# Output projection and norm of tokens 256 to 511 placed in the last 12 attention steps

## The chip, the cores and the metric

The kernel runs on all 8 cores of one Trainium2 chip. Each core computes a quarter of one of the two sequences and talks to no other core. The metric is the device time of the slowest core in microseconds (us).

A core has TensorE (PE: matrix products, weight loads shown as PEld), VectorE (DVE), ScalarE (ACT), GpSimd (POOL) and SyncE (SP, which issues the DMAs here). Each works through its own list of instructions in order and waits on semaphores for the others.

## The reference

An adapter layer (not touched by the change) is followed by one transformer block with a gate:

```python
h = layernorm(x, gamma1, beta1)
Q, K, V = h @ Wq + bq, h @ Wk + bk, h @ Wv + bv            # 16 heads of 32
attn = softmax(where(causal, Q @ K.T / sqrt(32), -inf))
ctx = attn @ V
x1 = x + ctx @ Wo + bo
h2 = layernorm(x1, gamma2, beta2)
ff = gelu(h2 @ W1 + b1) @ W2 + b2
x2 = x1 + ff
return x + g * (x2 - x)
```

Shapes: 2 sequences of 2048 tokens, width 512, MLP width 2048, all float32.

## The kernel before

A core owns 512 query tokens, in four tiles of 128 (tiles 0 to 3; "right" is tiles 2 and 3, tokens 256 to 511, "left" is tiles 0 and 1). `KD` = 4 is the number of 128-wide pieces of the width of 512. A float32 product is made of three passes: each operand is split into a rounded high part and a low rest (`_hi`, `_lo`), and `product3` (L57 to L59) issues high x high, low x high and high x low.

The program has three stages, and each is an `nc.Block()` with one list of instructions for each engine: `project` (adapter and Q, K, V), `attend`, `mlp`.

`attend` goes through blocks of work (head group, token range): groups 0 to 2 whole, then group 3 right (block 3, 16 steps), then group 3 left (block 4, 8 steps). A step (b, k) handles 128 keys. PE's list of a step is: the scores of the step (L1723), the causal term (`hide`, L1734), then `weigh` of the step two earlier: values into `ps_o` (L1751) and sums into `ps_sum` (L1763). ACT makes the exponentials (`probs`, L1596). Between these, PE computes score maxima for the next block into the two banks `ps_m` (L109, L1697), and DVE reduces them. The last maxima belong to block 4 and are finished in step (3, 11). When a block ends, its context is divided by the sums: ACT copies `ps_o` to `o_sb` (L1583), DVE turns and inverts the sums (`sum_t`, `rec`, `rec_b`, L1664 to L1669), POOL multiplies and splits (`cx`, `ct_hi`, `ct_lo`, L1537 to L1541; semaphore `ct_split`). Wo's high and low parts (`wo_hi`, `wo_lo`) and x + bo (`x1`, printed as `x`) are prepared during blocks 2 and 3.

`mlp` opens with the division of block 4 (DVE L2037 to L2041, POOL L1944 to L1948). PE projects tile after tile (`project_out`, into `ps_acc`), in the order 2, 3, 0, 1. For each tile, `statistics` (DVE: x1 = projection + x1 at L2047, variance L2049 to L2053), `inverse_std` (POOL, `rstd`, L1957), `norm_of` (DVE, `shift`, L2024) and `normalise` (ACT, `nrm`, L1982) make the norm. Two tiles at a time are then transposed by PE (`transposes`, L2123), scaled by gamma and beta (`affine` on ACT gives `h_hi`, L1992; `h_whole` on DVE, L2033) and split (`h_lo`: right half on POOL L1966, left half on DVE L2070). `hidden(f)` is the product with W1 for 128 hidden units, `output(f)` the one with W2. `keep_streaming` issues products whose result nobody reads (L2129). POOL then turns to `w_lo` (L1953), the low parts of the later weights, each of which follows ACT's `w_hi` (L1978).

PE's list in `mlp` before reads:

```python
            project_out(2)
            project_out(3)
            pe.wait_ge(ct_split, DIVIDED)
            project_out(0)
            project_out(1, range(0, KD // 2))
            transposes(1)
            project_out(1, range(KD // 2, KD))
            keep_streaming(ps_h[1], 8)
            pe.wait_ge(low_right, 2)
            hidden(0, halves_of[1])
            transposes(0)
            hidden(1, halves_of[1])
            keep_streaming(late.ps_o, 7)
            pe.wait_ge(low_left, 2)
            hidden(0, LEFT)
```

## Time and profile before

| | us |
|---|---|
| median of 3 runs | 475.16 |
| runs | 472.71, 475.16, 475.51 |
| the profiled execution | 472.46 |
| its span, slowest core (core 0) | 470.7 |
| spans of the 8 cores | 462.2 to 470.7 |
| PE busy | 438.1 (93%) |
| DVE busy | 285.9 (61%) |
| ACT busy | 209.4 (44%) |
| POOL busy | 231.4 (49%) |
| mean granted PE clock, core 0 / core 3 | 0.982 / 0.993 |

The profiled execution's own time is 472.46 us; its span from the first to the last instruction is 470.7 us. Times in the rows count from the start of the span. A row of a timeline is one instruction or a run of like ones: start, duration, engine, line, names written and read, count, and in brackets the engine's idle time ahead of it and what ended it. The ends of matrix products are modelled, so that consecutive ones overlap in the rows; their starts are what to read. A row of a window is a stretch of time, its length, the busy time (and count) of PE, PEld, DVE, ACT and POOL, then PEclk, the DMA engines' busy share and GB/s. PEclk is the granted clock of PE as a share of full speed (2.4 GHz).

### The profile page before, as it was taken

How to read it: one execution, taken by the hardware profiler on the slowest of the kernel's cores; microseconds unless marked ns; L12 is line 12 of the kernel's file. 1: busy time of each engine (PE TensorE's matmuls, PEld its weight loads, DVE VectorE, ACT ScalarE, POOL GpSimd, SP SyncE). 2: the span in 40 equal slices, each digit the busy share in tenths (PEclk: the TensorE clock that was granted, in tenths of full speed). 3: DMA queues.
4: the chain of work that ended last, by engine and by line, in shares of the span. 5: the costliest groups of instructions: out<-in, count | busy, mean ns of one | idle time of the engine just before them, and what ended most of it. 6: DMA issues, size and time to landing. Idle time of an engine off the chain costs nothing. (4 is left out here: it accounts for less than half of the span.)

```text
span 470.7 us, 7967 instructions; the slowest of 8 cores (462.2 to 470.7 us)
## 1 busy us (share of the span) xinstructions
PE 438.1 (93%) x2990; PEld 323.6 (69%) x2990; DVE 285.9 (61%) x551; ACT 209.4 (44%) x399; POOL 231.4 (49%) x302
## 2 busy tenths in 40 slices
PE   8788989999979997899999999999999889999996
PEld 7656867887858885544654565566678768888884
DVE  4589977949633885577586755556204577733533
ACT  3348358194654640344354438536642462332210
POOL 1299887959752220165134805736612566545500
PEclk9899999999999999799999999999999899999999
DMA  6991267271299689813348266004005234321003
GB/s 164 325 289 41 87 173 173 76 203 47 80 183 186 166 202 248 182 25 68 70 101 191 69 136 143 16 3 113 4 1 143 86 98 109 106 72 42 0 1 91
DMA packets 36042, 53.12 MB, mean 113 GB/s; under 512 B 3344, under 2 KB 13712, under 8 KB 36000
## 3 DMA queue, kind: packets, MB, share of 16 engines
q1 hardware_dynamic: 35648, 52.22, 43.3%
q8 instruction: 24, 0.39, 0.3%
q10 hardware_dynamic: 322, 0.31, 0.2%
q14 instruction: 16, 0.13, 0.1%
q0 software_dynamic: 32, 0.07, 0.0%
HBM read 39.68 MB, written 12.19 MB: 110 GB/s over the span
## 5 line engine op out<-in xcount | busy, mean ns | idle before, releaser
L1596 ACT ACTIVATE probs<-ps_s 128x512 f32<-128x512 f32 (+9 forms) x172 | 76.5, 510 | 99.3 <-PE ps_s L1734 95.0
L1723 PEld LDWEIGHTS ps_s<-q_stack,k_stack 98*128 98x128 f32 x288 | 47.3, 191 | 26.1 <-ACT probs L1596 20.4
L1723 PE MATMUL ps_s<-q_stack,k_stack 98*128 98x256 f32 (+15 forms) x288 | 64.2, 316 | 0.4 <-ACT probs L1596 0.4
L1631 DVE TENSOR_REDUCE mpart<-ps_m 128x1 f32<-128x512 f32 x72 | 47.6, 688 | 25.7 <-PE ps_m L109 25.6
L1953 POOL TENSOR_TENSOR w_lo<-w_stage,w_hi 128x512 fp32r<-128x512 f32 x28 | 42.3, 1535 | 31.6 <-ACT w_hi L1978 31.6
L109 PE MATMUL ps_m<-k_stack,q_stack 96*128 96x512 f32 x120 | 53.4, 453 | 3.9 <-DVE mpart L1634 1.8
L1567 POOL TENSOR_TENSOR pair<-probs 128x480 f32<-128x480 f32 (+3 forms) x48 | 46.9, 1005 | 3.8 <-ACT probs L1596 3.8
L1634 DVE CUSTOM_DVE_ANT_0 junk_b<-ps_m,mask_keys 128x512 bf16<-128x512 f32 x48 | 32.4, 690 | 25.1 <-PE ps_m L109 24.4
L1751 PE MATMUL ps_o<-probs,v_all 128*32 128x256 f32 (+15 forms) x576 | 44.2, 379 | 1.1 <-ACT o_sb L1583 1.1
L1563 POOL COPY pair<-probs 128x128 f32<-128x128 f32 x12 | 3.5, 291 | 76.4 <-ACT probs L1596 52.8
L109 PEld LDWEIGHTS ps_m<-k_stack,q_stack 96*128 96x128 f32 x120 | 22.8, 192 | 22.7 <-DVE mpart L1631 13.8
L2077 DVE CAST act_hi<-act_f 128x512 fp32r<-128x512 f32 x16 | 8.3, 519 | 40.5 <-ACT act_f L2013 40.5
L2013 ACT ACTIVATE act_f<-ps_h,col_c 128x512 f32<-128x512 f32 x16 | 11.0, 685 | 48.0 <-PE ps_h L59 48.0
L57 PE MATMUL ps_main<-ht_hi,wk_hi 128*128 128x512 f32 x64 | 26.4, 412 | 3.2 <-POOL ht_lo L529 3.2
L686 ACT ACTIVATE nrm<-xn,shift_a,rstd_a 128x512 f32<-128x512 f32 x16 | 13.0, 810 | 34.8 <-POOL shift_a L525 34.8
L529 POOL TENSOR_TENSOR ht_lo<-htf,ht_hi 128x512 fp32r<-128x512 f32 x16 | 21.0, 1311 | 12.0 <-ACT ht_hi L701 12.0
L57 PE MATMUL ps_main<-wv_hi,ht_hi 128*128 128x512 f32 x64 | 25.8, 403 | 1.0 <-POOL ht_lo L529 1.0
L59 PE MATMUL ps_main<-ht_hi,wk_lo 128*128 128x512 f32 x64 | 25.7, 402 | 0.0
L58 PE MATMUL ps_main<-ht_lo,wk_hi 128*128 128x512 f32 x64 | 25.7, 402 | 0.0
L57 PE MATMUL ps_acc<-w_hi,act_hi 128*128 128x512 f32 x64 | 25.0, 391 | 0.5 <-DVE act_lo L2079 0.5
L59 PE MATMUL ps_main<-wv_hi,ht_lo 128*128 128x512 f32 x64 | 25.3, 395 | 0.0
L58 PE MATMUL ps_main<-wv_lo,ht_hi 128*128 128x512 f32 x64 | 25.2, 394 | 0.0
(253 smaller groups left out, 1050.5 us busy)
## 6 DMA issues: line engine op xcount, KB each, us to landing
k_stack<-k_scratch SPq DMA_DIRECT2D x48, 256.0 KB, 5.4
k_scratch<-qk_out SPq DMA_DIRECT2D x16, 512.0 KB, 7.0
...
```

What stands on the lines that cost most here:

```text
L57: pe.matmul(out, left[0], right[0], start=start, stop=False)
L58: pe.matmul(out, left[0], right[1], start=False, stop=False)
L59: return pe.matmul(out, left[1], right[0], start=False, stop=stop)
L109: return pe.matmul(ps, q_stack[0:KROWS, h, q * P:(q + 1) * P], k_stack[0:KROWS, c, h, :], start=True, stop=True)
L529: pool.tensor_tensor(hts[m % 2][1][:, :, tile_of(t)], in_parts(htf[t % 2][:, :]), hts[m % 2][0][:, :, tile_of(t)].bitcast(F32), ALU.subtra ...
L1567: pool.tensor_tensor(pair[:, h, offset(n):end], first[:, h, offset(n):end], second[:, h, offset(n):end], ALU.add).then_inc(pair_added, 1)
L1596: nc.scalar.activation(probs[n % PROBS][:, h:h + together, off:end], scored.rearrange("p (h t) -> p h t", h=together), ACT.Exp, scale=SCAL ...
L1631: nc.vector.tensor_reduce(out, ps[:, :], AX.X, ALU.max).then_inc(unit_free, 1)
L1634: nc.vector.tensor_tensor_reduce(junk[:, i % RING, :], ps[:, :], mask[:, :], 1.0, LOWEST, ALU.add, ALU.max, out).then_inc(unit_free, 1)
L1723: mm = pe.matmul(ps_s[s % SCORE_BANKS][:, at:at + end - off], ks[g % 2][0:MROWS, k // CT, h, k % CT * P:(k % CT + 1) * P], qs[g % 3][0:MRO ...
L1751: mm = pe.matmul(ps_o[h * DH:(h + 1) * DH, off:end], v_all[:, k, g * P + h * DH:g * P + (h + 1) * DH], probs[n % PROBS][:, h, off:end], st ...
L1953: pool.tensor_tensor(halves(n)[1], staged(n), halves(n)[0].bitcast(F32), ALU.subtract).then_inc(w_split, 1)
```

## The change

Tiles 2 and 3 are projected inside `attend`. Each of their eight groups of three products (tile t, piece k) gets a place behind a step of blocks 3 and 4, and the sums stand in the two `ps_m` banks, which no maxima use any more. Their statistics and normalisation stand at the end of the attention's lists of DVE, POOL and ACT. `mlp` opens on PE with the transposes of tiles 2 and 3 and projects tiles 0 and 1 only. The right half's `h_lo` moves from POOL to DVE. The load of `col` and the constant `half` move to `attend`. The PSUM names of `mlp` are laid out anew.

```diff
+    LAST_B = NB - 1
+    early_tiles = [2, 3]
+    early_at = dict(zip([(LAST_B - 1, 12), (LAST_B - 1, 13), (LAST_B - 1, 14), (LAST_B - 1, 15), (LAST_B, 1), (LAST_B, 3)],
+                        [(t, k) for t in early_tiles for k in range(KD - 1)]))
...
@@ attend, block.sync @@
                     sp.wait_ge(pv_done, last_step[b - 1] + 1)
+                    sp.dma_start(late.col[:, :], cols).then_inc(late.col_loaded, 16)
                     sp.dma_start(late.bo[:, :], rows[:, R_BO, :]).then_inc(bo_loaded, 16)
@@ attend, block.gpsimd, at its end @@
+            pool.wait_ge(late.half_made, 1)
+            for i, t in enumerate(early_tiles):
+                inverse_std(pool, late, t, i)
@@ attend, block.scalar @@
+                if n == len(steps) - 2:
+                    normalise_late(nc, act, late, early_tiles[0], 0)
+            normalise_late(nc, act, late, early_tiles[1], 1)
@@ attend, block.vector, at its end @@
+            for i, t in enumerate(early_tiles):
+                statistics(nc, dve, late, t, i, ps_m[i][:, :])
+                norm_shift(nc, dve, late, t, i)
@@ attend, block.tensor @@
+            def project_early(t, k):
+                if (t, k) == (early_tiles[0], 0):
+                    pe.wait_ge(unit_free, len(units))
+                    pe.wait_ge(wo_split, KD)
+                    pe.wait_ge(ct_split, last_block[KD - 2] + 1)
+                if (t, k) == (early_tiles[0], KD - 1):
+                    pe.wait_ge(ct_split, LAST_B)
+                last = product3(pe, ps_m[early_tiles.index(t)][:, :], [c[:, k, t * P:(t + 1) * P] for c in cts],
+                                [w[:, k, :] for w in wos], k == 0, k == KD - 1)
+                if k == KD - 1:
+                    last.then_inc(late.projected, 1)
...
                 for u in rest:
                     unit(u)
+                if steps[n] in early_at:
+                    project_early(*early_at[steps[n]])
+                if steps[n] == (LAST_B, LAG + 2):
+                    for t in early_tiles:
+                        project_early(t, KD - 1)
@@ mlp, block.gpsimd @@
-            inverse_std(2)
-            inverse_std(3)
-            inverse_std(0)
-            for i in range(2):
-                k = slice(2 * i, 2 * i + 2)
-                pool.wait_ge(ht_hi, KD)
-                pool.wait_ge(htf_done, KD)
-                pool.tensor_tensor(hts[1][:, k, halves_of[1]], htf[1][:, k, :], hts[0][:, k, halves_of[1]].bitcast(F32),
-                                   ALU.subtract).then_inc(low_right, 1)
-            inverse_std(1)
+            for t in (0, 1):
+                inverse_std(pool, late, t, place[t])
@@ mlp, block.scalar @@
-            act.wait_ge(col_loaded, 16)
-            normalise(2)
-            normalise(3)
             affine(1)
-            normalise(0)
+            normalise_late(nc, act, late, 0, place[0])
             piece_hi(KD)
-            normalise(1)
+            normalise_late(nc, act, late, 1, place[1])
@@ mlp, block.vector @@
-            statistics(2)
-            norm_of(2)
-            statistics(3)
-            norm_of(3)
-            dve.wait_ge(col_loaded, 16)
-            statistics(0)
             h_whole(1)
-            norm_of(0)
-            statistics(1)
-            norm_of(1)
+            h_low(1, halves_of[1], low_right)
+            for t in (0, 1):
+                statistics(nc, dve, late, t, place[t], ps_p[t][:, :])
+                norm_shift(nc, dve, late, t, place[t])
             h_whole(0)
...
+            h_low(0, LEFT, low_left)
@@ mlp, block.tensor @@
-            project_out(2)
-            project_out(3)
+            transposes(1)
+            project_out(0, range(KD - 1))
+            project_out(1, range(1))
             pe.wait_ge(ct_split, DIVIDED)
-            project_out(0)
-            project_out(1, range(0, KD // 2))
-            transposes(1)
-            project_out(1, range(KD // 2, KD))
-            keep_streaming(ps_h[1], 8)
+            project_out(0, range(KD - 1, KD))
+            project_out(1, range(1, KD))
             pe.wait_ge(low_right, 2)
             hidden(0, halves_of[1])
+            hidden(1, halves_of[1])
+            keep_streaming(ps_acc[2], 2)
             transposes(0)
-            hidden(1, halves_of[1])
-            keep_streaming(late.ps_o, 7)
+            keep_streaming(ps_acc[2], 14)
             pe.wait_ge(low_left, 2)
```

The new functions `statistics`, `inverse_std`, `norm_shift` and `normalise_late` hold the same instructions as the old local ones.

PE in the changed kernel, step (4, 4) and the first scores of step (4, 5); `L1772` are scores, `L1783` the causal term, `L1800` values, `L1812` sums:

```order
L1772 MATMUL ps_s<-q_stack,k_stack 128x128 x4
L1783 MATMUL ps_s<-causal,ident_h 128x32 x4
L1800 MATMUL ps_o<-probs,v_all 32x192 x4
L1812 MATMUL ps_sum<-probs,ones 32x192 x4
L57 MATMUL ps_m<-wo_hi,ct_hi 128x512
L58 MATMUL ps_m<-wo_lo,ct_hi 128x512
L59 MATMUL ps_m<-wo_hi,ct_lo 128x512
L57 MATMUL ps_m<-wo_hi,ct_hi 128x512
L58 MATMUL ps_m<-wo_lo,ct_hi 128x512
L59 MATMUL ps_m<-wo_hi,ct_lo 128x512
L1772 MATMUL ps_s<-q_stack,k_stack 128x96 x4
```

The six products into `ps_m` are new there, the last group of tile 2 and that of tile 3; before, the scores of step (4, 5) followed the sums at once. The other six groups stand one each behind steps (3, 12) to (3, 15), (4, 1) and (4, 3).

ACT at the seam of `attend` and `mlp`, before (the two branches are the seam):

```order
L1596 ACTIVATE probs<-ps_s 128x4x64
L1596 ACTIVATE probs<-ps_s 128x4x32
L1409 UNCONDITIONAL_BRANCH
L1972 UNCONDITIONAL_BRANCH
L1995 ACTIVATE o_sb<-ps_o 128x256
L1982 ACTIVATE nrm_c<-x_2412,shift_c,rstd_c 128x512 x2
L1992 ACTIVATE h_hi<-ps_o,col_c 128x256 x2
L1992 ACTIVATE h_hi<-ps_sum,col_c 128x256 x2
```

ACT at the same place in the changed kernel:

```order
L1639 ACTIVATE probs<-ps_s 128x4x64
L129 ACTIVATE nrm_c<-x_2412,shift_c,rstd_c 128x512
L1639 ACTIVATE probs<-ps_s 128x4x32
L129 ACTIVATE nrm_c<-x_2412,shift_c,rstd_c 128x512
L1446 UNCONDITIONAL_BRANCH
L2009 UNCONDITIONAL_BRANCH
L2027 ACTIVATE o_sb<-ps_o 128x256
L2024 ACTIVATE h_hi<-ps_h,col_c 128x256 x4
L129 ACTIVATE nrm_c<-x_2412,shift_c,rstd_c 128x512
```

Tile 2's normalisation stands ahead of the last exponential, tile 3's is ACT's last instruction of `attend`, and the copy to `o_sb` stands behind both.

DVE in the changed kernel from the seam on:

```order
L1446 UNCONDITIONAL_BRANCH
L2048 UNCONDITIONAL_BRANCH
L2060 STREAM_TRANSPOSE sum_t<-ps_sum 128x256
L2062 RECIPROCAL rec<-sum_t 128x8
L2064 STREAM_TRANSPOSE rec_b<-rec 128x256
L2056 TENSOR_SCALAR h_whole_5220<-ps_h,col_c 128x256 x4
L2072 TENSOR_TENSOR h_lo<-h_whole_5220,h_hi 128x2x256 x2
L104 TENSOR_TENSOR x_2412<-ps_acc,x_2412 128x512
L106 BN_STATS stats_c<-x_2412 128x6
L108 BN_AGGR mean_var_c<-stats_c 128x2
L110 TENSOR_SCALAR veps_c<-mean_var_c 128x1
L122 SCALAR_TENSOR_TENSOR shift_c<-mean_var_c,rstd_c 128x1
```

`h_whole` and `h_lo` of the right half stand ahead of the statistics of tiles 0 and 1; before, four `statistics` stood there, with `h_whole` behind the third, and this `h_lo` was POOL's.

## Rows read from the trace of the kernel before

**Rows 1.** The head of the page.

```profile
span 470.7 us, 7967 instructions; the slowest of 8 cores (462.2 to 470.7 us)
```

**Rows 2.** Timeline of ACT, last exponential (columns explained above).

```profile
354.62 0.28 ACT L1596 ACTIVATE probs<-ps_s 128x128 f32<-128x128 f32 x1 [0.86 <-PE ps_s L1734]
```

**Rows 3.** Timeline of PE, steps (4, 0) to (4, 7) of the attention.

```profile
347.08 0.64 PE L1751 MATMUL ps_o<-probs,v_all 128*32 128x256 f32 x8 [0.41 <-ACT o_sb L1583]
...
351.18 0.65 PE L1723 MATMUL ps_s<-q_stack,k_stack 98*128 98x96 f32 x4
...
355.10 0.25 PE L1763 MATMUL ps_sum<-probs,ones 128*32 128x32 f32 x8
```

**Rows 4.** Timeline of PE, opening of the MLP.

```profile
355.73 0.47 PE L57 MATMUL ps_acc<-wo_hi,ct_hi 128*128 128x512 f32 x1 [0.39 <-PEq L1409]
...
365.36 0.60 PE L2123 MATMUL ps_o<-ident,nrm_c 128*128 128x128 f32 x4
...
371.48 0.39 PE L57 MATMUL ps_h<-h_hi,w_first_hi 128*128 128x256 f32 x1 [1.88 <-POOL h_lo L1966]
...
374.10 1.77 PE L2123 MATMUL ps_acc<-ident,nrm_c 128*128 128x128 f32 x8 [0.22 <-ACT nrm_c L1982]
375.63 0.36 PE L57 MATMUL ps_h<-h_hi,w_first_hi 128*128 128x256 f32 x1
...
377.14 1.78 PE L2129 MATMUL ps_o<-ct_hi 128*128 128x512 f32 x7
380.49 0.38 PE L57 MATMUL ps_h<-h_hi,w_first_hi 128*128 128x256 f32 x1 [1.56 <-DVE h_lo L2070]
```

**Rows 5.** Timeline of DVE, opening of the MLP.

```profile
355.73 0.45 DVE L2037 STREAM_TRANSPOSE sum_t<-ps_sum 128x256 f32<-128x256 f32 x1 [8.55 <-PEq L1409]
...
356.45 0.45 DVE L2041 STREAM_TRANSPOSE rec_b<-rec 128x256 f32<-128x256 f32 x1
358.75 0.69 DVE L2047 TENSOR_TENSOR x<-ps_acc,x 128x512 f32<-128x512 f32 x1 [1.85 <-PE ps_acc L59]
...
361.27 0.16 DVE L2024 SCALAR_TENSOR_TENSOR shift_c<-mean_var_c,rstd_c 128x1 f32<-128x1 f32 x1 [0.69 <-POOL rstd_c L1957]
361.47 0.69 DVE L2047 TENSOR_TENSOR x<-ps_acc,x 128x512 f32<-128x512 f32 x1
```

**Rows 6.** Timeline of POOL, last attention steps and opening of the MLP.

```profile
348.67 0.74 POOL L1541 TENSOR_TENSOR ct_lo<-cx,ct_hi 128x256 fp32r<-128x256 f32 x1
...
358.32 0.76 POOL L1948 TENSOR_TENSOR ct_lo<-cx,ct_hi 128x256 fp32r<-128x256 f32 x1
...
371.89 1.29 POOL L1953 TENSOR_TENSOR w_lo<-w_stage,w_hi 128x512 fp32r<-128x512 f32 x1
...
378.56 3.01 POOL L1953 TENSOR_TENSOR w_lo<-w_stage,w_hi 128x512 fp32r<-128x512 f32 x2 [2.65 <-ACT w_hi L1978]
```

**Rows 7.** Timeline of ACT, opening of the MLP.

```profile
364.16 0.82 ACT L1982 ACTIVATE nrm_c<-x,shift_c,rstd_c 128x512 f32<-128x512 f32 x1 [1.82 <-DVE shift_c L2024]
366.43 1.02 ACT L1992 ACTIVATE h_hi<-ps_o,col_c 128x256 fp32r<-128x256 f32 x2 [1.46 <-PE ps_sum L2123]
...
373.23 0.81 ACT L1982 ACTIVATE nrm_c<-x,shift_c,rstd_c 128x512 f32<-128x512 f32 x1 [3.31 <-DVE shift_c L2024]
```

**Rows 8.** Tiles shift_c and h_lo: count, ns of one (min/median/max), first and last start.

```profile
L2024 DVE SCALAR_TENSOR_TENSOR shift_c<-mean_var_c,rstd_c x4: 150/160/1232, 361.3 to 372.0; 128x1 f32<-128x1 f32 x4
...
L2070 DVE TENSOR_TENSOR h_lo<-h_whole,h_hi x2: 692/1222/1753, 378.1 to 378.7; 128x512 fp32r<-128x512 f32 x2
```

**Rows 9.** Windows on cores 0 and 4; timeline of PE, core 4.

```profile
372.00:376.00 4.00, 3.78 (x21) 3.49 (x21) 1.29 (x2) 1.42 (x3) 2.44 (x2) 0.57 0.21 66
...
371.20:375.20 4.00, 3.06 (x27) 2.86 (x26) 1.90 (x3) 1.99 (x4) 2.54 (x3) 1.00 0.21 70
...
373.41 1.09 PE L2123 MATMUL ps_acc<-ident,nrm_c 128*128 128x128 f32 x8 [0.94 <-ACT nrm_c L1982]
...
379.12 0.39 PE L57 MATMUL ps_h<-h_hi,w_first_hi 128*128 128x256 f32 x1 [1.57 <-DVE h_lo L2070]
```

More of the change, by code:

```diff
@@ L98, with statistics, inverse_std, norm_shift @@
 SCALE = float(1.0 / DH ** 0.5)
+def statistics(nc, dve, late, t, place, projected_in):
+    dve.wait_ge(late.projected, place + 1)
+    nc.vector.tensor_tensor(late.x1[:, t, :], projected_in, late.x1[:, t, :], ALU.add).then_inc(late.x1_done, 1)
+    dve.wait_ge(late.x1_done, place + 1)
+    nc.vector.bn_stats(late.stats[:, t, :], late.x1[:, t, :]).then_inc(late.stats_done, 1)
+    dve.wait_ge(late.stats_done, place + 1)
+    nc.vector.bn_aggr(late.mean_var[:, t, :], late.stats[:, t, :]).then_inc(late.aggr_done, 1)
+    dve.wait_ge(late.aggr_done, place + 1)
+    nc.vector.tensor_scalar(late.veps[:, t:t + 1], late.mean_var[:, t, 1:2], EPS, None, ALU.add).then_inc(late.veps_done, 1)
+def inverse_std(pool, late, t, place):
+    pool.wait_ge(late.veps_done, place + 1)
+    pool.tensor_tensor(late.rstd[:, t:t + 1], late.veps[:, t:t + 1], late.half[:, t:t + 1], ALU.pow).then_inc(late.rstd_done, 1)
+def norm_shift(nc, dve, late, t, place):
+    dve.wait_ge(late.rstd_done, place + 1)
+    nc.vector.scalar_tensor_tensor(out=late.shift[:, t:t + 1], in0=late.mean_var[:, t, 0:1], scalar=-1.0,
+                                   in1=late.rstd[:, t:t + 1], op0=ALU.mult, op1=ALU.mult).then_inc(late.shift_done, 1)
+def normalise_late(nc, act, late, t, place):
+    act.wait_ge(late.shift_done, place + 1)
+    nc.scalar.activation(late.nrm[:, t, :], late.x1[:, t, :], ACT.Identity, scale=late.rstd[:, t:t + 1],
+                         bias=late.shift[:, t:t + 1]).then_inc(late.nrm_done, 1)
 def max_units(b, g, lo, hi):
@@ L1311, in _, with attend @@
             keep_streaming(10)
-def attend(nc, k_s, q_s, x0_s, wo, rows, w1, v_all, cts, wos, sh, late):
+def attend(nc, k_s, q_s, x0_s, wo, cols, rows, w1, v_all, cts, wos, sh, late):
     QT = OWN // P
@@ L1526, in _ @@
             sp.wait_ge(x0_loaded, 16 * KD)
+            sp.wait_ge(late.col_loaded, 16)
         @block.gpsimd
@@ L1568, in add_pair @@
                                        ALU.add).then_inc(pair_added, 1)
+            pool.memset(late.half[:, :], -0.5).then_inc(late.half_made, 1)
             for n, (b, k) in enumerate(steps):
@@ L1811, in mlp @@
         stage = sb("w_stage", [P, STAGES, D])
-        col = sb("col_c", [P, COLS])
+        col = late.col
         gb2 = sb("gb2", [P, D])
@@ L1815, in mlp @@
         ident = sh.ident
-        half = sb("half_c", [P, TT])
         htf = [over(f"h2_whole{i}", [P, KD, 2 * P], sh.ks_at[1] + RING * D * 4 + i * KD * 2 * P * 4) for i in range(2)]
         x1 = late.x1
-        nrm = over("nrm_c", [P, TT, D], sh.ks_at[0] + TT * D * 4)
+        nrm = late.nrm
         hts = [over(f"h2_{half}", [P, KD, OWN], sh.ks_at[0] + (2 + i) * KD * OWN * 4, F32R)
@@ L1939, in _ @@
         def _(pool):
-            pool.memset(half[:, :], -0.5).then_inc(half_made, 1)
-            pool.wait_ge(half_made, 1)
             pool.wait_ge(rec_turned, DIVIDED)
@@ L1978, in piece_hi @@
                 nc.scalar.activation(halves(n)[0], staged(n), ACT.Copy).then_inc(w_hi, 1)
-            def normalise(t):
-                act.wait_ge(shift_done, place[t] + 1)
-                nc.scalar.activation(nrm[:, t, :], x1[:, t, :], ACT.Identity, scale=rstd[:, t:t + 1],
-                                     bias=shift[:, t:t + 1]).then_inc(nrm_done, 1)
             def affine(pair):
@@ L2116, in transposes @@
                 pe.wait_ge(nrm_done, 2 * turn_of[pair] + 2)
-                if pair:
+                if not pair:
                     pe.wait_ge(o_taken, DIVIDED)
@@ L2220, in program @@
             late.cx = ctx.enter_context(nc.sbuf_tensor("cx", [P, OWN], F32))
+            late.nrm = nc.alloc_sbuf_tensor_at("nrm_c", [P, CHUNKS, D], F32, offset=sh.ks_at[0] + CHUNKS * D * 4)
+            late.col = ctx.enter_context(nc.sbuf_tensor("col_c", [P, COLS], F32))
+            late.stats = ctx.enter_context(nc.sbuf_tensor("stats_c", [P, CHUNKS, 6], F32))
+            late.mean_var = ctx.enter_context(nc.sbuf_tensor("mean_var_c", [P, CHUNKS, 2], F32))
+            late.veps = ctx.enter_context(nc.sbuf_tensor("veps_c", [P, CHUNKS], F32))
+            late.rstd = ctx.enter_context(nc.sbuf_tensor("rstd_c", [P, CHUNKS], F32))
+            late.shift = ctx.enter_context(nc.sbuf_tensor("shift_c", [P, CHUNKS], F32))
+            late.half = ctx.enter_context(nc.sbuf_tensor("half_c", [P, CHUNKS], F32))
             late.ps_o = ctx.enter_context(nc.psum_tensor("ps_o", [P, OWN], F32))
@@ L2229, in program @@
             late.ct_split = ctx.enter_context(nc.semaphore("ct_split"))
-            attend(nc, k_s, q_s, x0_s, wo, rows, w1, v_all, cts, wos, sh, late)
+            late.half_made = ctx.enter_context(nc.semaphore("half_made_c"))
+            late.col_loaded = ctx.enter_context(nc.semaphore("col_loaded_c"))
+            late.projected = ctx.enter_context(nc.semaphore("projected"))
+            late.x1_done = ctx.enter_context(nc.semaphore("x1_done"))
+            late.stats_done = ctx.enter_context(nc.semaphore("stats_done_c"))
+            late.aggr_done = ctx.enter_context(nc.semaphore("aggr_done_c"))
+            late.veps_done = ctx.enter_context(nc.semaphore("veps_done_c"))
+            late.rstd_done = ctx.enter_context(nc.semaphore("rstd_done_c"))
+            late.shift_done = ctx.enter_context(nc.semaphore("shift_done_c"))
+            late.nrm_done = ctx.enter_context(nc.semaphore("nrm_done_c"))
+            attend(nc, k_s, q_s, x0_s, wo, cols, rows, w1, v_all, cts, wos, sh, late)
             mlp(nc, v_all, cts, wos, cols, rows, gates, w1, w2, out, sh, late)
```

52 lines of the change are left out of this document (11 added, 41 removed).

## The prediction

> **What bounds the kernel now.** I read the views in this order: the page's head, the timeline of TensorE (PE) over the last attention steps and the opening of the MLP, the timelines of DVE, POOL and ACT there, then the same stretch on another core.
>
> The slowest core's span is 470.7 us [rows 1]. In the last attention steps PE is the pace: ACT sits idle 0.86 us before an exponential, released by PE [rows 2], and PE's only idle time is 0.41 us, where step (4, 0)'s values wait for `o_sb` [rows 3]. PE's last attention product ends at 355.35 (355.10 + 0.25). PE and DVE then both start the MLP at 355.73, though DVE had been done for 8.55 us [rows 3 to 5]: **the block's end is a barrier**, which opens 0.38 us after the last engine's last instruction. I call its opening T0; before, T0 = 355.73.
>
> In the opening PE issues 42 projection products in 9.63 us, 0.229 each (355.73 to 365.36) [rows 4]. Later it streams dummies and still idles twice: 1.88 us for POOL's `h_lo`, 1.56 for DVE's [rows 4]. The second wait ends one chain: norm of tile 1, transposes, affine, `h_lo`. Behind it stands the first product of `hidden(0, LEFT)`, at 380.49. I call its start E; from there on nothing is changed. Before, E is T0 + 24.76. The question is what T0 and E - T0 become.
>
> **1. Products inserted into the attention.** Eight groups of three come in. At 0.229 a product, a group is 0.69 us, and since PE is the pace it lengthens its step by that. Bounds: a transpose, little more than a weight load, costs 1.09 / 8 = 0.14 us [rows 9]; a group costs 0.83 if its first load shows, 0.55 if its wide products hide the load of the scores behind it. I take 0.69, for both happen once in a group. Six groups stand ahead of step (4, 4)'s end; the one behind step (4, 1) also covers the 0.41 us wait for `o_sb`, which goes. Step (4, 5), which began at 351.18 [rows 3], would begin, were it not for the last two groups, at 351.18 + 6 x 0.69 - 0.41 = 354.91.
>
> The new wait there, `ct_split >= 4`, is met: POOL's `ct_lo` ended at 349.41 (348.67 + 0.74) [rows 6]. The four groups ahead of its releaser move it to 352.2, 2.7 us before it is asked for. That distance is the cover; without it PE would stand with three attention steps queued behind it. `unit_free` and `wo_split` are older still.
>
> **2. Norm of tiles 2 and 3.** DVE's first addition started 3.02 us behind the first of twelve products (358.75 - 355.73), 0.27 behind their 2.75. So it can now start at 354.91 + 0.69 + 0.27 = 355.87. From there to the end of the second normalisation (364.16 + 0.82) took 6.23 us through DVE, POOL, DVE and ACT [rows 5, 7]. I keep that: it ends at 362.10. PE's attention work ends at 355.35 + 8 x 0.69 - 0.41 = 360.46. ACT has tile 2's normalisation ahead of its last exponential; `shift` is there 2.7 us behind 355.87, at 358.6, and with 0.82 us for it the exponential starts about when its scores arrive. A few tenths late would be hidden too, since the norm ends 1.6 us behind PE.
>
> **So the barrier now waits for tile 3's norm and not for PE**: T0 = 362.10 + 0.38 = 362.48, 6.75 later. The 5.5 us of projection (24 x 0.229) left the MLP, but T0 pays more than that.
>
> **3. From T0 to E in the new order.** Times are counted from T0.
> - DVE's divide steps end at 1.17 (356.90 - 355.73) [rows 5]. PE's eight transposes come first; their reader followed their start by 1.07 (366.43 - 365.36) [rows 4, 7]. Four `h_whole` beside four `h_hi`, 2.05 us: done at 3.3.
> - The right half's `h_lo` moves from POOL to DVE. DVE's own two took 0.69 and 1.75 [rows 8], the second beside POOL's `w_lo` from 378.56 [rows 6]. Here POOL has ended `ct_lo` at 3.35 (359.08 - 355.73) and has nothing to do. Bounds 1.4 and 3.5 us for two; I take 1.4. Done at 4.8.
> - PE: transposes to 0.8, twelve products to 3.55, `ct_split` at 3.35, tile 0 readable at 4.5, tile 1 at 6.5: both in time for DVE, the first by 0.3 only. The 24 products of `hidden` on the right at 0.126 (375.63 to 377.14 for twelve [rows 4]) and two dummies end at 9.8.
> - `statistics(0)` starts at 4.83; the next tile's addition follows by 2.72 (361.47 - 358.75), at 7.55; its `shift` is due 2.52 later (361.27 - 358.75), at 10.07 [rows 5].
> - Tile 1's `shift` took 1.23 us where the others took 0.16 [rows 8], and POOL went on just ahead of it with `w_lo`, 371.89 to 373.18 [rows 6]. The two still follow one another so, with `w_hi` ready, so I keep 1.23: normalisation from 11.3.
> - From that start to E: 380.49 - 373.23 = 7.26 [rows 4, 7]. The 14 dummies behind the transposes fit into it (1.77 + 14 x 0.229, some 5 of the 6.4 left). E = T0 + 18.56.
>
> At `shift` and the second `h_lo` the rows show DVE held until POOL's instruction ends. The Trainium skill (SBUF — State Buffer, section SBUF: two separate sides) states an exclusive lock on a shared port pair, held for the whole instruction, for a DVE operation with two SBUF inputs against a GpSimd one that reads SBUF; the trace agrees. By that rule `h_lo` on DVE costs 1.4 us while POOL is idle; by the mean of DVE's two passes, 1.22, the sum would be 1.0 higher.
>
> **Sum.** New E = 362.48 + 18.56 = 381.04 against 380.49: **+0.6 us**. The barrier is 6.75 later, the opening 6.20 shorter. The weight loads start 6.8 later, but their first reader stands some 8 behind T0. `col`'s load moves ahead of `bo`'s on SP's queue, during the attention, where POOL reads `bo` late. I cost both at nothing; the covers are these distances, and beyond them each costs its excess.
>
> The profiled execution took 472.46 us, below the median of 475.16. The sum on it is 473.0; on the median it is **475.8**, my forecast. About 1% (4.75 us) is what a measurement here can tell from no change.
>
> **Rivals.**
> - **The clock falls behind the barrier** (slower). PE would idle 2.0 us ahead of T0 and some 2.3 ahead of the second transposes. Before, it idled 1.88, and core 0's clock then stood at 0.57 for 4 us, which is near the lower of the two levels, 1.2 GHz; core 4 had the same gap and stayed at 1.00 [rows 9]. That cost core 0 0.7 us (transposes to E 6.39 against 5.71) [rows 4, 9], and my 7.26 holds it. A fall right behind T0 takes 0.43 x 4 = 1.7 us of PE's work: tile 0 is readable at 6.2, the DVE chain slips by 1.4, and the time is 477.2. It decides from tile 0 later than 4.8 behind T0. The Trainium skill (TensorE: Matmul & The Clock Gate, section What's actually happening) says the gate follows how busy the engine has been recently; by that rule the longer gaps make it likelier.
> - **No collision and no fall** (faster). `shift` goes ahead of `w_lo`, 1.07 less, and the clock stays up, 0.7 less: -1.2, 474.0. Against it: the order of the two is unchanged.
> - **The inserted groups are hidden** in idle time that PE's modelled ends don't show: T0 up to 4.1 earlier, -3.5, 471.7. Against it: ACT's waits for PE in each step.
> - **The opening hardly shortens** because DVE and POOL collide at the moved `h_lo` too: 2.1 more, +2.7, 477.9. Against it: POOL's only work there ends at 3.35.
>
> **Chances.** Forecast case 0.50, by itself -0.3 to +1.5 for the group's price; clock 0.22; no collision 0.13; hidden groups 0.08; collision at `h_lo` 0.07. The slowest of eight cores decides, and their spans, 462.2 to 470.7, differ by earlier stalls that have nothing to do with this, so I widen by what the runs shown spread (2.8 us). Low: 474.0 less two thirds of that, 472; high: 477.2 plus the same, 479. Faster by over 1% needs hidden groups and low draws: 0.08; slower by over 1%: 0.06; within it 0.86.
>
> **What would show it.** Right: the inserted products run without a wait at step (4, 4); ACT's normalisation of tile 3 is the last instruction before the MLP; its first `h_lo` pair on DVE takes 0.69 each; tile 1's `shift` takes 1.2; E stands about 18.6 behind T0. Wrong: engines that start the MLP before tile 3's norm ends, a group well under 0.55 us, or a later wait of PE for weights.

## The result and the profile after

The changed kernel's median is 479.71 us over 21 runs (472.78 to 516.12), beside 475.15 us over 21 runs of the kernel before (469.22 to 479.60). The ratio is 1.0072, 95% interval 1.0039 to 1.0105: 3.4 us slower, between 1.9 and 5.0, within the 1% that counts as no change. It leaves out the runs in which one die's clock was lowered for long stretches, of which the changed kernel's held more; so it is not the ratio of the two medians. On the kernel before's median it gives 478.6 us, against a forecast of 475.8 and a range of 472 to 479.

The profiled execution took 476.45 us. This is the head of its page:

```profile
span 474.6 us, 7968 instructions; the slowest of 8 cores (466.2 to 474.6 us)
```

It answers to [rows 1], 470.7 us. To find the 3.9 us between them I cut both traces at three marks that both kernels have: a small transposition of the last maxima ahead of the last attention group (the anchor), the block's end T0, and E, the first product of `hidden(0, LEFT)`. The anchor's row, in the kernel before (core 0) and in the changed one (core 2):

```profile
337.11 0.27 PE L1697 MATMUL ps_m<-ident,mcol 128*16 128x128 f32 x1
```

```profile
339.70 0.28 PE L1746 MATMUL ps_m<-ident,mcol 128*16 128x128 f32 x1
```

A span is printed to 0.1 us, so a time from E to the end is good to 0.05.

| mark | before, core 0 | after, core 2 | before, 8 cores | after, 8 cores |
|---|---|---|---|---|
| anchor from the start | 337.11 | 339.70 | 328.95 to 337.27 | 331.61 to 339.70 |
| anchor to T0 | 18.62 | 25.31 | 18.62 to 18.63 | 25.31 |
| T0 to E | 24.76 | 17.74 | 24.07 to 24.76 | 17.40 to 18.25 |
| E to the end | 90.21 | 91.85 | 90.11 to 90.21 | 91.85 to 91.95 |

Read the last two columns first. Ahead of the anchor the two kernels have the same instructions on PE, DVE and ACT (on POOL one constant is new), and cores of one execution differ there by 8 us. Behind it they agree to under 1 us, and from E to the end to 0.1, and so small effects can be read. From the anchor to E the best cores took 42.69 us before and 42.71 after. **From E to the end all eight cores took 1.7 us more.**

TensorE (PE), core 2 of the changed kernel, from the first of the two inserted groups behind step (4, 4) to E. The columns are start and length in us, engine, line, operation, tiles and shapes, count, and in brackets the idle time ahead with what ended it.

```profile
357.54 0.50 PE L57 MATMUL ps_m<-wo_hi,ct_hi 128*128 128x512 f32 x1
...
358.35 0.40 PE L57 MATMUL ps_m<-wo_hi,ct_hi 128*128 128x512 f32 x1
...
359.05 0.55 PE L1772 MATMUL ps_s<-q_stack,k_stack 98*128 98x96 f32 x4
...
362.87 0.25 PE L1812 MATMUL ps_sum<-probs,ones 128*32 128x32 f32 x8
365.01 1.06 PE L2133 MATMUL ps_h<-ident,nrm_c 128*128 128x128 f32 x8 [1.89 <-PEq L1446]
...
374.23 0.63 PE L2139 MATMUL ps_acc<-ct_hi 128*128 128x512 f32 x2
376.69 0.66 PE L2133 MATMUL ps_o<-ident,nrm_c 128*128 128x128 f32 x4 [1.82 <-ACT nrm_c L129]
...
377.76 4.83 PE L2139 MATMUL ps_acc<-ct_hi 128*128 128x512 f32 x14
...
382.75 0.39 PE L57 MATMUL ps_h<-h_hi,w_first_hi 128*128 128x256 f32 x1 [0.17 <-DVE h_lo L2072]
```

The groups that wait for `ct_split >= 4` begin with no idle time and take 357.54 to 359.05, 0.75 each. PE's attention work ends at 363.12, then it idles 1.89 us, released by its sequencer: the block's end. DVE, ACT and POOL on the same core say for whom it waited:

```profile
358.55 0.69 DVE L104 TENSOR_TENSOR x<-ps_m,x 128x512 f32<-128x512 f32 x1 [5.94 <-PE ps_m L59]
...
361.21 0.69 DVE L104 TENSOR_TENSOR x<-ps_m,x 128x512 f32<-128x512 f32 x1
...
363.69 0.16 DVE L122 SCALAR_TENSOR_TENSOR shift_c<-mean_var_c,rstd_c 128x1 f32<-128x1 f32 x1 [0.66 <-POOL rstd_c L116]
365.01 0.45 DVE L2060 STREAM_TRANSPOSE sum_t<-ps_sum 128x256 f32<-128x256 f32 x1 [1.16 <-PEq L1446]
...
368.27 1.29 DVE L2072 TENSOR_TENSOR h_lo<-h_whole,h_hi 128x512 fp32r<-128x512 f32 x2
369.52 0.69 DVE L104 TENSOR_TENSOR x<-ps_acc,x 128x512 f32<-128x512 f32 x1
...
372.01 0.16 DVE L122 SCALAR_TENSOR_TENSOR shift_c<-mean_var_c,rstd_c 128x1 f32<-128x1 f32 x1 [0.66 <-POOL rstd_c L116]
...
374.57 1.21 DVE L122 SCALAR_TENSOR_TENSOR shift_c<-mean_var_c,rstd_c 128x1 f32<-128x1 f32 x1 [0.66 <-POOL rstd_c L116]
```

```profile
361.44 0.80 ACT L129 ACTIVATE nrm_c<-x,shift_c,rstd_c 128x512 f32<-128x512 f32 x1
362.40 0.28 ACT L1639 ACTIVATE probs<-ps_s 128x128 f32<-128x128 f32 x1 [0.16 <-PE ps_s L1783]
363.89 0.81 ACT L129 ACTIVATE nrm_c<-x,shift_c,rstd_c 128x512 f32<-128x512 f32 x1 [1.22 <-DVE shift_c L122]
...
375.82 0.81 ACT L129 ACTIVATE nrm_c<-x,shift_c,rstd_c 128x512 f32<-128x512 f32 x1 [2.27 <-DVE shift_c L122]
```

```profile
354.09 0.73 POOL L1580 TENSOR_TENSOR ct_lo<-cx,ct_hi 128x256 fp32r<-128x256 f32 x1
...
374.51 1.26 POOL L2002 TENSOR_TENSOR w_lo<-w_stage,w_hi 128x512 fp32r<-128x512 f32 x1
```

ACT's normalisation of tile 3 ends at 364.70, last of all, and T0 follows 0.31 behind. In the opening DVE's two `h_lo` take 1.29 us together, and the second tile's `shift` 1.21, starting 0.06 behind POOL's `w_lo`.

Last, one window of the MLP, 40 us in which PE was never idle: first the kernel before on core 0, then the changed one on core 2. Columns: window, its length, busy time with the number of instructions of PE, its weight loads, DVE, ACT and POOL, the granted clock, the DMA engines' share, GB/s.

```profile
400.00:440.00 40.00, 40.00 (x178) 33.14 (x177) 16.75 (x19) 12.10 (x21) 18.33 (x13) 1.00 0.22 65
```

```profile
400.00:440.00 40.00, 40.00 (x174) 32.36 (x173) 17.90 (x20) 11.06 (x19) 20.26 (x14) 1.00 0.21 66
```

Same time, full clock in both, 174 products for 178. The mean distance between the starts of two 128x512 products, over all of them behind E, is 226.8 ns before and 231.9 after, on each of the eight cores (the expectations below have 226.7 and 231.7 for it). The MLP behind E has 336 of them (64 groups into `ps_acc` and 48 into `ps_h`, of three); 336 x 5.1 ns is 1.71 us, which is the loss. The weight loads did not change: 33.14 / 177 and 32.36 / 173 are both 187 ns.

### The profile page after: what moved, and what is told of

The parts are those of the page before. It is cut to its first block and busy times, and to the rows that moved or that the text cites. A ratio compares the mean times of both kernels' runs of the same rounds, so it can differ in the third digit from the quotient of the medians.

```text
span 474.6 us, 7968 instructions; the slowest of 8 cores (466.2 to 474.6 us)
## 1 busy us (share of the span) xinstructions
PE 441.8 (93%) x2991; PEld 324.6 (68%) x2991; DVE 285.9 (60%) x553; ACT 209.6 (44%) x399; POOL 229.0 (48%) x300
## 5 line engine op out<-in xcount | busy, mean ns | idle before, releaser
L1772 PEld LDWEIGHTS ps_s<-q_stack,k_stack 98*128 98x128 f32 x288 | 48.3, 193 | 25.4 <-ACT probs L1639 19.1
L1772 PE MATMUL ps_s<-q_stack,k_stack 98*128 98x256 f32 (+15 forms) x288 | 63.7, 315 | 0.3 <-ACT probs L1639 0.3
L1800 PE MATMUL ps_o<-probs,v_all 128*32 128x256 f32 (+15 forms) x576 | 45.1, 386 | 0.4 <-ACT o_sb L1626 0.4
L59 PE MATMUL ps_acc<-w_hi,act_lo 128*128 128x512 f32 x64 | 25.2, 394 | 0.0
```

What stands on the lines that cost most here:

```text
L59: return pe.matmul(out, left[1], right[0], start=False, stop=stop)
L1772: mm = pe.matmul(ps_s[s % SCORE_BANKS][:, at:at + end - off], ks[g % 2][0:MROWS, k // CT, h, k % CT * P:(k % CT + 1) * P], qs[g % 3][0:MRO ...
L1800: mm = pe.matmul(ps_o[h * DH:(h + 1) * DH, off:end], v_all[:, k, g * P + h * DH:g * P + (h + 1) * DH], probs[n % PROBS][:, h, off:end], st ...
```

## The experiments

### First question: why does every product behind E take longer?

The diff changes nothing there but the places of things. The new norm buffers are allocated ahead of the attention's own (576 bytes a partition), which moves the attention's `probs` and one `q_stack`, and the MLP's `w_lo`, `w_stage` and the small buffers behind them, but not `w_hi`, `h_hi`, `h_lo` and the `act` pairs. `w_lo`, one of the four kinds of operand that the products read, goes from byte 176256 to 176832. Divided by 256 the first leaves 128, as do the addresses of all the other product operands; the second leaves 192. The change also gives the `ps_acc` tiles other PSUM banks. Theories: A, `w_lo`'s address; B, the banks; C, anything else that it changes, such as where the instructions lie in memory.

**64 bytes more.** The changed kernel, `w_lo` at 176896, remainder 0:

```diff
             late.half = ctx.enter_context(nc.sbuf_tensor("half_c", [P, CHUNKS], F32))
+            late.pad = ctx.enter_context(nc.sbuf_tensor("pad", [P, 16], F32))
```

> The changed kernel with one unused 64-byte tensor ahead of the attention's own buffers, so that probs, w_lo and w_stage stand on a multiple of 128 bytes again, as before the change (act_f stays on 32 bytes beyond 64). From E (start of hidden(0, LEFT)) to the end the changed kernel takes 91.9 us on every core, the kernel before 90.2; a product in the MLP is 231.7 ns from its like, before 226.7. Theory A (a shifted SBUF address of what PE or its neighbours read costs 5 ns a product): 90.2 us and 227 ns. Theory B (the new order of the PSUM banks): stays at 91.9. Theory C (place of the instructions in memory): stays at 91.9.

Measured: 472.53 us in one run; E to the end 91.20 to 91.36 us, neither 90.2 nor 91.9. The lines of the MLP (window 382 to 476; line, tiles, count, busy us, mean ns) tell where the part that stayed sits:

```profile
L58 PE MATMUL ps_acc<-w_lo,act_hi 128*128 128x512 f32 x64 | 25.3, 395 | 0.0
L57 PE MATMUL ps_acc<-w_hi,act_hi 128*128 128x512 f32 x64 | 25.0, 391 | 0.5 <-DVE act_lo L2089 0.5
L59 PE MATMUL ps_acc<-w_hi,act_lo 128*128 128x512 f32 x64 | 24.9, 388 | 0.0
L59 PE MATMUL ps_h<-h_hi,w_lo 128*128 128x512 f32 x48 | 19.1, 397 | 0.0
L58 PE MATMUL ps_h<-h_lo,w_hi 128*128 128x512 f32 x48 | 19.0, 396 | 0.0
L57 PE MATMUL ps_h<-h_hi,w_hi 128*128 128x512 f32 x48 | 18.7, 389 | 0.0
```

These durations overlap the next product by some 160 ns; what counts is that some are longer. Into `ps_acc` only the product that reads `w_lo` is slow (395 for about 389), into `ps_h` the one that reads it and the one before. By their starts these three are 232 to 234 ns from the next product. The other three kinds are at their old 388 to 391, and 226 to 227 from the next. The slowness sits at one operand, as A has it, but A as it was put down (90.2 us at this address) missed: this address does not undo it.

**The gate buffer moved.** The changed kernel, the `act_f` buffers back on a multiple of 64:

```diff
         gate = sb("gate", [P, 2])
+        pad = sb("pad", [P, 8])
```

> The changed kernel with 32 unused bytes behind the gate, so that act_f alone stands on a multiple of 64 bytes again; w_lo and w_stage stay 64 bytes off a multiple of 128. If act_f's address is the cause (theory A2, through the reads and writes of DVE and ACT), E to end is 90.2 us; if it is the address of w_lo, or the banks or the instructions, it stays at 91.9 us.

Measured: 473.67 us in one run, E to the end 91.86 to 91.99. No effect.

**The banks alone.** The kernel before, with `ps_acc` in the banks that the change gives it:

```diff
-        ps_acc = [ctx.enter_context(nc.psum_tensor(f"ps_acc{i}", [P, D], F32)) for i in range(TT)]
+        in_turn = {t: ctx.enter_context(nc.psum_tensor(f"ps_acc{t}", [P, D], F32)) for t in (2, 3, 0, 1)}
+        ps_acc = [in_turn[t] for t in range(TT)]
```

> The kernel before with the PSUM banks of the accumulators in the order of the changed kernel (tiles 2, 3, 0, 1) and nothing else. Theory B: E to end becomes 91.9 us and a product 231.7 ns. Theories A and C: 90.2 us and 226.7 ns as before.

Measured: 476.91 us in one run, E to the end 90.12 to 90.20 on all cores. B is out.

**The shift alone.** The kernel before with 576 empty bytes, nothing else:

```diff
             late.cx = ctx.enter_context(nc.sbuf_tensor("cx", [P, OWN], F32))
+            late.pad = ctx.enter_context(nc.sbuf_tensor("pad", [P, 144], F32))
```

> The kernel before with an unused tensor of 576 bytes ahead of the attention's own buffers, the same shift that the change makes: probs, w_lo and w_stage stand 64 bytes off a multiple of 128. Theory A: E to end becomes 91.9 us and a product 231.7 ns. Theories B and C: stays at 90.2 us.

Measured: 479.7 us in one run; E to the end 91.86 to 91.92, products 231.3 ns apart into `ps_acc` and 232.6 into `ps_h`, as in the changed kernel. The same window, on core 2:

```profile
400.00:440.00 40.00, 40.00 (x175) 32.34 (x174) 15.07 (x19) 12.10 (x21) 19.57 (x14) 1.00 0.17 53
```

The block's end (18.63 behind the anchor) and T0 to E (24.07 at best) are the kernel before's. So the shift makes the whole 1.7 us with no instruction changed; C is out.

**`w_lo` kept, the rest shifted.** The kernel before, the 576 bytes behind `w_lo`:

```diff
         ring = [over("w_hi", [P, RING, D], sh.ks_at[1], F32R), sb("w_lo", [P, RING, D], F32R)]
+        pad = sb("pad", [P, 144])
```

> The kernel before with 576 unused bytes behind w_lo: w_lo keeps its address, w_stage, gb2 and act_f move as in the run that moved all of them. If w_lo's own address is the cause: E to end 90.2 us. If it is that of w_stage or act_f (written and read by the other engines beside PE's reads): 91.9 us.

Measured: 474.73 us in one run. On cores 4 to 7, whose clock was full, E to the end is 90.13 to 90.19; core 5's window:

```profile
400.00:440.00 40.00, 40.00 (x178) 33.14 (x177) 16.99 (x18) 12.75 (x22) 20.59 (x15) 1.00 0.18 53
```

178 products again: it is `w_lo`'s own address and not `w_stage`'s. (Here, and in three more kernels below, cores 0 to 3 had a granted clock of 0.93 to 0.98 from 400 to 440 us; from E to the end only cores 4 to 7 are read there.)

**`w_lo` moved on, to remainder 128.** The changed kernel, 192 bytes ahead of `w_lo` (177024):

```diff
+        pad = sb("pad", [P, 48])
         ring = [over("w_hi", [P, RING, D], sh.ks_at[1], F32R), sb("w_lo", [P, RING, D], F32R)]
```

> The changed kernel with 192 unused bytes ahead of w_lo in the MLP alone: w_lo stands at 177024, 768 bytes beyond where it stood before the change (3 x 256), w_stage too. Theory A' (what counts is w_lo's address modulo 256): E to end 90.2 us, as before the change. If the modulus is 512 or larger: something between 90.2 and 91.9. If the shift acts through the attention's buffers: 91.9. The opening stays: T0 25.31 behind the anchor (the turn of the last maxima), E 17.4 behind T0 where the clock stays up.

Measured: 474.92 us in one run, E to the end 90.09 to 90.22 on cores 4 to 7. Core 5's window has 178 products once more:

```profile
400.00:440.00 40.00, 40.00 (x178) 33.14 (x177) 17.16 (x19) 12.65 (x23) 20.31 (x14) 1.00 0.17 53
```

All of the 1.7 us is back, at an address 768 bytes from the first and not equal to it. `w_stage` moves by the same 192 bytes here, but the run before has shown that its place does not matter. Taken together:

| kernel | w_lo at | remainder by 256 | ns between products, ps_acc / ps_h | E to the end |
|---|---|---|---|---|
| before, banks, only stage | 176256 | 128 | 226.8 / 226.7 | 90.1 to 90.2 |
| after, shift alone | 176832 | 192 | 231.3 / 232.6 | 91.9 |
| 64 bytes more | 176896 | 0 | 229.1 / 231.1 | 91.2 to 91.4 |
| 192 bytes more | 177024 | 128 | as before | 90.1 to 90.2 |

In all these kernels the other product operands of the MLP stand at remainder 128. That it is the same remainder that counts, and not the value 128, is seen in the opening: the projection's four operands (`ct_hi`, `ct_lo`, `wo_hi`, `wo_lo`) all stand at remainder 64, and their products too are 227 ns apart (median, with the clock up).

The shift of the attention's own buffers costs nothing that can be seen: from the attention's start to the anchor the best core took 146.4 to 146.5 us in the three kernels that have them at their old addresses and 146.2 to 146.7 in the nine that have them 576 bytes on.

**The same kernel, timed:**

> The changed kernel with w_lo's address put right (192 unused bytes ahead of it in the MLP), timed. The change itself costs nothing between the anchor and E (42.7 us where the clock stays up, before 42.7), and the 1.7 us of the MLP's products are taken back. Theory (the address was the whole loss that belongs to the kernel): ratio to the kernel before 1.000, within 0.3%. Rival (the new order loses elsewhere too, for instance in more stretches of low clock): still 1.003 or more.

Measured: ratio 0.9949 [0.9901, 0.9997] against the kernel before, median 479.59 over 12 runs beside 476.87 over 23. In its profile E to the end is 90.13 to 90.19 on all eight cores. The step from 1.0072 to 0.9949 is 1.2%, 5.8 us, where the padding gives back 1.7: more than I can account for. The two ratios were taken beside different runs of the kernel before (21 with a median of 475.15 us, 23 with 476.87), and the two intervals' near edges (1.0039 and 0.9997) are 2.0 us apart, which would fit. I take the 1.7 us from the traces, where every core shows it, and not from these ratios.

### Second question: the barrier, and what stands behind it

**Tile 2's products sooner.** The changed kernel; all four groups of tile 2 go ahead of tile 3's last two, so that DVE and POOL can begin on tile 2 while PE still adds up tile 3:

```diff
-                        [(t, k) for t in early_tiles for k in range(KD - 1)]))
+                        [(2, 0), (2, 1), (2, 2), (3, 0), (3, 1), (2, KD - 1)]))
...
-                    for t in early_tiles:
-                        project_early(t, KD - 1)
+                    for k in (KD - 2, KD - 1):
+                        project_early(3, k)
```

> The changed kernel with tile 2's last group behind step (4, 3) and tile 3's last two behind (4, 4); the number of products is the same. Theory (the barrier waits for tile 3's norm, which starts too late): tile 2's statistics start 2.4 us sooner, tile 3's only when its product ends, ACT's last normalisation ends about 0.4 us behind PE's last attention product, so T0 comes 24.15 us behind the anchor in place of 25.31. Rival (the barrier waits for PE or for nothing that moves here): stays at 25.3. E - T0 stays 17.4.

Measured: 473.07 us at best of two runs (482.23 the other). Anchor to T0 is 23.98 to 23.99 on all cores, 1.32 less. DVE, ACT and PE of core 1:

```profile
352.94 0.69 DVE L104 TENSOR_TENSOR x<-ps_m,x 128x512 f32<-128x512 f32 x1 [3.74 <-PE ps_m L59]
```

```profile
358.99 0.28 ACT L1639 ACTIVATE probs<-ps_s 128x128 f32<-128x128 f32 x1 [0.15 <-PE ps_s L1783]
359.16 0.81 ACT L129 ACTIVATE nrm_c<-x,shift_c,rstd_c 128x512 f32<-128x512 f32 x1
```

```profile
360.27 1.06 PE L2133 MATMUL ps_h<-ident,nrm_c 128*128 128x128 f32 x8 [0.57 <-PEq L1446]
```

The chain of the norms is no longer what the barrier waits for: ACT's last normalisation stands directly behind its last exponential, so ACT itself ends last, and PE's gap ahead of the barrier falls from 1.89 to 0.57. The anchor to E is 41.38, against 42.71.

**The collision at `shift` taken away.** The changed kernel, POOL's `w_lo` held until the second tile's `shift` is done:

```diff
                 inverse_std(pool, late, t, place[t])
+            pool.wait_ge(late.shift_done, TT)
             for n in range(KD, len(pieces)):
```

> The changed kernel in which POOL waits for the fourth shift before its first w_lo. Theory (DVE's last shift is held by POOL's w_lo, 1.21 us against 0.16, and this lies on the path to E): shift 0.16, E 1.05 sooner, E - T0 16.35 on cores whose clock stays up. Rival (the dummies or the weights set E): E - T0 stays near 17.4.

Measured: 475.79 us at best of three runs (478.48 and 481.23 the others). DVE, core 6, tile 0's addition and tile 1's `shift`:

```profile
370.29 0.69 DVE L104 TENSOR_TENSOR x<-ps_acc,x 128x512 f32<-128x512 f32 x1 [0.77 <-PE ps_acc L59]
...
375.33 0.16 DVE L122 SCALAR_TENSOR_TENSOR shift_c<-mean_var_c,rstd_c 128x1 f32<-128x1 f32 x1 [0.66 <-POOL rstd_c L116]
```

`shift` takes 0.16 us instead of 1.21, and T0 to E is 16.33 to 16.35 on the three cores whose clock stayed up, at best 1.07 less than 17.40, which is what the prediction said it was worth. The Trainium skill (SBUF — State Buffer, section SBUF: two separate sides) says that a DVE operation with two SBUF inputs and a GpSimd one that reads SBUF lock each other out of a shared port pair, and that whichever starts first holds it for its whole instruction; the trace agrees, since in the changed kernel the one-column operation, 0.06 us behind POOL's, was held to the end of POOL's 1.26 us.

Core 6 shows the other thing of this run. Its PE at the barrier:

```profile
364.13 1.90 PE L2134 MATMUL ps_h<-ident,nrm_c 128*128 128x128 f32 x8 [1.89 <-PEq L1446]
```

Eight transposes took 1.90 us, not 1.06: the granted clock is 0.57 over the 4 us behind T0, near the lower of the two levels, 1.2 GHz, after an idle time of 1.89 us, and the products up to 367.5 are slow too. Tile 0's addition then waits 0.77 us for PE, which it never did with the clock up, and E comes at T0 + 17.98 on this core, 17.76 to 17.96 on cores 0, 2 and 3. That is the first rival of the prediction, at a price of 1.4 to 1.6 us.

**The gap filled.** To see whether the gap brings the fall, the changed kernel with eight dummy products at the end of PE's attention work, behind the addition of tile 2:

```diff
                 weigh(n)
+            pe.wait_ge(late.x1_done, 1)
+            for _ in range(8):
+                pe.matmul(ps_m[0][:, :], cts[0][:, 0, 0:P], cts[0][:, 1, :], start=True, stop=True)
```

> The changed kernel with 8 dummy products behind PE's last attention product, so that PE idles about 0.1 us ahead of the barrier in place of 1.89. Their result is not read. T0 stays 25.31 behind the anchor. In the looks so far with the 1.89 us gap the clock had fallen in the first 4 us behind T0 on 8 of 40 cores. Theory (the idle time ahead of the barrier brings the fall): 0 of 8 cores here. Rival (falls come anyhow): one or two cores. E to end stays at 91.9 where undisturbed.

Measured: 475.0 us in one run. PE, core 0:

```profile
359.81 1.06 PE L2135 MATMUL ps_h<-ident,nrm_c 128*128 128x128 f32 x8 [0.30 <-PEq L1446]
```

No core's clock fell in the first 4 us behind the barrier; the dummies end later than the norm, so T0 comes 0.45 us later on every core, and anchor to E is 43.15 to 43.17 at best. As a repair it costs 0.45 us each time to save some 1.5 us on a quarter of the cores.

Counting the cores whose clock fell in the first 4 us behind the barrier: with a gap of 1.89 us ahead of it 12 of 48 (the changed kernel 0 of 8; then 1, 1, 2, 4 and 4 in the five variants that keep the gap), with a gap of 0.57 us or less 0 of 32 (four variants). The granted clock over these 4 us was 0.57 to 0.68 where it fell. Without the die whose clock was low in the MLP too, it is 9 of 40 against 0 of 28. The Trainium skill (TensorE: Matmul & The Clock Gate, section What's actually happening) says that the gate follows how busy the engine has been recently; the counts agree. A second, later fall, in the gap ahead of tile 0's transposes (1.82 us), is the commoner one: the granted clock was 0.57 to 0.60 from T0 + 12 to T0 + 16 on five of the changed kernel's eight cores, core 2 among them, where the 14 dummies take 4.83 us and PE idles 0.17 us for the second `h_lo` instead of 1.43.

### The three repairs together

The changed kernel with `w_lo` at remainder 128, tile 2's products sooner and POOL held for `shift` (the three diffs above):

> The changed kernel with three edits: w_lo's address, tile 2's last group one step sooner, POOL's first w_lo behind the last shift. If the three are independent: T0 23.98 behind the anchor, E 16.35 behind T0, E to end 90.2. From anchor to E that is 40.3 against 42.7 before the change, so 2.4 us less: ratio 0.995. If low clock at the opening eats it: 0.998 to 1.000.

Measured: median 472.5 us over 6 runs beside 476.87 over 23, ratio 0.9887 [0.9813, 0.9960]. The profile's head and PE on core 4:

```profile
span 470.0 us, 7969 instructions; the slowest of 8 cores (460.4 to 470.0 us)
```

```profile
363.55 1.07 PE L2135 MATMUL ps_h<-ident,nrm_c 128*128 128x128 f32 x8 [0.57 <-PEq L1446]
...
374.19 0.66 PE L2135 MATMUL ps_o<-ident,nrm_c 128*128 128x128 f32 x4 [0.77 <-ACT nrm_c L129]
...
379.90 0.39 PE L57 MATMUL ps_h<-h_hi,w_first_hi 128*128 128x256 f32 x1 [1.41 <-DVE h_lo L2074]
```

Anchor to T0 23.98 to 23.99, T0 to E 16.33 to 16.36, E to the end 90.10 to 90.20, on all eight cores; no clock fell in the opening, for both gaps are now short. Anchor to E is 40.32 against 42.69 before, 2.4 us less or a ratio of 0.995; the measured interval contains that at its upper end. By the ratio this version is 0.4 to 1.9% faster than the kernel before. It was not timed beside the changed kernel; by the marks it is 4.1 us shorter from the anchor to the end (40.32 + 90.15 against 42.71 + 91.90).

**Remainders set in the first stage too.** The combined kernel; the buffers that the first stage's products read are moved so that more of them leave equal remainders:

```diff
         causal_f = sb("mask_diag", [P, OWN_ROWS])
+        pad_a = sb("pad_a", [P, 32])
...
-        pad = sb("pad", [P, 48])
+        pad = sb("pad", [P, 32])
...
         sh.ones = kept("ones", [P, DH])
+        sh.pad = kept("pad_shared", [P, 16])
```

> The combined kernel with 64 unused bytes behind ones, 128 behind mask_diag and 128 in place of 192 ahead of w_lo, so that the operands of the projections in the first stage and of the MLP all stand 128 bytes beyond a multiple of 256. In the first stage a product of 512 columns is 230 to 234 ns from its like, with operands at 64, 128 and 192 beyond a multiple of 256. Theory (products are 227 ns apart when the buffers that PE reads in turn have the same remainder modulo 256): 227 ns there, some 500 products by 5 ns = 2.5 us at most, 1 to 2 us off the time where PE sets the pace: ratio 0.992. Rival (the remainder of w_lo alone matters, for a reason peculiar to the MLP): as the combined kernel.

Measured: ratio 0.9951 [0.9912, 0.9990], median 474.07 over 12 runs. The products of the first stage did come closer together (core 4, 40 to 120 us: 231.1 and 231.3 ns in the combined kernel, 227.7 and 227.3 here; later ones hardly, 232.4 to 231.8). But from the attention's start to the anchor no core was below 147.44 us, where the other thirteen kernels' best cores take 146.2 to 146.7: some 1 us lost in the attention, where several buffers moved as well. It is not the places of `probs` and `q_stack` alone: they are those of the run with 64 bytes more, whose best core took 146.46. The cause stays open. The two intervals, 0.9813 to 0.9960 and 0.9912 to 0.9990, overlap, so the timing does not tell this kernel and the combined one apart; a gain is not shown.

## Why the prediction came out as it did

The change was forecast to leave the time within 1%, at 475.8 us; it did, at 478.6. Up to E the mechanism held, with two distances somewhat too long. Behind E a term of 1.7 us was left out. That the time is inside the range, 0.4 us below its top, is in part luck: the range was widened for the spread of runs, not for anything of this kind.

**The inserted groups: right.** 0.69 us was taken for a group, with 0.55 and 0.83 as bounds; the two behind step (4, 4) took 0.75 each. PE's attention work ended 5.18 us later behind the anchor (23.42 for 18.24), 5.11 was forecast. `ct_split` was met with room: `ct_lo` ended 2.7 us ahead of the first product that needs it (354.82 and 357.54), as forecast.

**The barrier waits for tile 3's norm: right.** ACT's normalisation is last, on every core T0 moved by 6.69 us, where 6.75 was forecast. Moving one chain forward (tile 2 sooner) moved the barrier 1.32 us, where the working of that experiment had 1.16.

**T0 to E: right in its mechanism, 0.5 us too long.** With 0.7 us for a clock fall the forecast was 18.56, without it 17.86; measured are 17.40 on cores without a fall and 17.74 to 18.25 with one, which puts the fall at 0.3 to 0.9. DVE's two `h_lo` took 1.29 us for 1.4, beside an idle POOL. The `shift` collision was 1.21 for 1.23; the experiment without it gained 1.07, the amount named for it. The 0.5 lie ahead of it: tile 0's addition started 4.51 behind T0 (369.52 - 365.01) for 4.83, and tile 1's followed by 2.57 for 2.72. Both distances were copied from the old opening, and stood for the new one only roughly.

**"From there on nothing is changed", and the rest costed at nothing: wrong.** This is the step that failed. The text looked behind E for late weight loads and found none, and there were none: apart from 0.5 us that the kernel before has too, PE waits for nothing there. But 336 products each took 5.1 ns more, and E to the end 1.7 us, since the change's 576 bytes moved an operand of theirs. A shift by the same number of bytes, in the kernel before, brings it; restoring the remainder takes it away. It was not one of the rivals either. Had this term been in the sum, it would have read +0.6 + 1.7 = +2.3 and 477.5 us; with the parts as measured, 1.7 and at the cores' median some 0.15 up to E, it is +1.9.

**The rivals.** The clock behind the barrier fell on 12 of 48 cores that had the gap, at least once in five of the six executions, at 1.3 to 2.3 us for a forecast of 1.4 (the two above 2 had a second fall behind the first); in the profiled execution of the changed kernel itself it fell on none. The 0.22 given was a chance for the slowest core's time, which these counts do not measure. The hidden groups did not occur (0.75 us each), nor the collision at the moved `h_lo` (1.29 us for two). No collision at `shift` came only when POOL was made to wait.

**What stays open.** The timing says +3.4 us (1.9 to 5.0), the marks say +1.9, its lower edge. Falls of the clock behind the barrier, which the execution shown did not have, would add to the slowest of eight cores. Over all kernels with the same opening the mean from the anchor to E is 43.03 us on 32 cores of the old one and 43.25 on 40 of the new one, 0.2 more; what it adds to the slowest core's time was not measured. In the profiled pair 2.59 of the 3.90 us stand ahead of the anchor, where both kernels do the same; cores of one execution vary there by more, and it proves nothing either way. Not settled either is the difference between 1.0072 and 0.9949 above. Why the remainder counts stays open as well: neither which two reads meet, nor whether POOL's writes of `w_lo` have a part in it.

## What to carry to other kernels

A buffer that a change adds moves all that is allocated behind it: compare the addresses of the operands of the hot products before and after, and cost a stage at nothing only when neither its instructions nor its operands' places change. When work goes from behind a block's end to ahead of it, the end waits for the slowest engine's last instruction, so follow each chain to it: the order of inserted pieces (here, all of one tile first) was worth 1.3 us by itself. Small differences on eight cores are read between marks inside the trace; the whole span hides 1.7 us that every core shows.

## What the runs showed of the chip

- The distance between 128x512 fp32r products went by where one operand buffer starts relative to the others: 226.8 ns at equal remainders by 256 (two different addresses), 231.3 to 232.6 at 64 off, 229.1 to 231.1 at 128 off. The weight loads stayed at 187 ns at equal remainders and at 64 off.
- The block's end comes 0.31 us behind the last instruction where ACT ended last (364.70 to 365.01), 0.38 where PE did.
- A one-column DVE operation took 0.16 us, and 1.21 when POOL's 1.26 us operation began 0.06 ahead of it.
- PE's granted clock fell to 0.57 to 0.68 over the 4 us behind a pause of 1.9 us on 12 of 48 cores, and on none of 32 behind 0.57 us or less; the same program and the same pause gave both outcomes on neighbouring cores.
